# 11 instead of 25 products of zeros at TensorE's start in an attention and expert layer on eight cores

### What does this kernel compute?

```python
x = x + attn(layernorm(x))          # x: 8 x 512 x 256
x = x + ffn(layernorm(x))

# attn: linear attention with decay, in chunks of 64; gamma = sigmoid(decay)
v = out32 @ W_write.T               # read key: token t, write key: token t-1
inter = einsum('bde,bce->bcd', W, r) * dec_inter
S = einsum('bcd,bed->bce', r, w)
intra = einsum('bce,bed->bcd', S * M, vv)
return out + alpha * (reads @ W_read.T)

# ffn: product keys, 4 heads, 8 of 4096 experts each, beside a gated MLP
q = hidden @ Wq.T; sim = einsum('pbthn,hkpn->pbthk', q, keys)
sx, ix = top_k(sim[0], 8); sy, iy = top_k(sim[1], 8)
scores, pk = top_k(all_scores, 8)
w = silu(einsum('btd,bthkd->bthk', hidden, down)) * softmax(scores)
experts = einsum('bthk,bthkd->btd', w, up)
return silu(hidden @ Wg.T) * (hidden @ Wu.T) @ Wd.T + experts
```

### What does the change do?

One constant: the number of products in the loop at L348.

```diff
         SCORE_BANK = (4, 5, 0, 1)
         FOLD_BANK = (6, 7, 0, 1)
-        WARM_UP = 25
+        WARM_UP = 11
```

### What did one profiled run look like?

One profiled execution on the slowest core, in us unless ns is written; L12 is line 12 of the kernel. 1 busy time (PEld: TensorE's weight loads), 2 busy tenths in 40 slices (PEclk: granted clock), 3 DMA queues, 4 the chain that ended last, 5 costly groups with the idle time before them and its releaser, 6 DMA issues.

```text
span 211.8 us, 3354 instructions; the slowest of 8 cores (209.9 to 211.8 us)
## 1 busy us (share of the span) xinstructions
PE 180.3 (85%) x1218; PEld 118.3 (56%) x1218; DVE 162.0 (77%) x377; ACT 125.8 (59%) x171; POOL 84.1 (40%) x43
## 2 busy tenths in 40 slices
PE   7899799689999847979999599919999477979994
PEld 2468674334443315648543366505788366969883
DVE  0838558798999999999740799999999999996100
ACT  2495695898478999459899489447635141243000
POOL 0130000077527997944146276626408330412400
PEclk9998889999888996999999979985999999999999
DMA  5999991099600110001120000101000012020000
GB/s 126 293 336 330 337 323 62 12 277 288 220 2 0 31 50 21 0 0 39 28 73 14 0 0 3 41 10 45 7 0 3 12 37 53 3 74 28 25 3 25
DMA packets 6209, 17.11 MB, mean 81 GB/s; under 512 B 1584, under 2 KB 2992, under 8 KB 4784
## 3 DMA queue, kind: packets, MB, share of 16 engines
q1 hardware_dynamic: 6048, 16.62, 26.0%
q10 hardware_dynamic: 144, 0.26, 0.4%
HBM read 13.73 MB, written 0.52 MB: 67 GB/s over the span
## 4 chain that ended last, share of the span: by engine, by line
DVE 37%; PE 15%; issue 9%; ACT 6%; DMA 1%; SPq 1%; POOL 1%; DVEq 0%; ACTq 0%
PE psum L538 9%; DVE late L1088 6%; PE psum L342 5%; DVE embs L284 4%; DVE scaled L1102 4%; DVE small L1052 4%; DVE late L992 2%; DVE scaled L1088 2%; DVE one_hot L1061 2%; DVE small L963 2%; ACT scaled L574 2%; DVE late L1003 1%; ACT zone L695 1%; DVE small L1057 1%; ACT embs L574 1%
## 5 line engine op out<-in xcount | busy, mean ns | idle before, releaser
L1240 POOL TENSOR_TENSOR embs<-scaled,embs 128x1024 f16<-128x1024 f32 x16 | 38.6, 2416 | 31.8 <-ACT embs L574 31.7
L342 PE MATMUL psum<-small,embs 128*128 128x512 f16 x192 | 46.5, 396 | 0.8 <-ACT zone L695 0.8
L538 PE MATMUL psum<-embs 128*128 128x256 f16 x384 | 43.4, 273 | 3.5 <-POOL embs L284 3.1
L538 PEld LDWEIGHTS psum<-embs 128*128 128x128 f16 x384 | 37.1, 98 | 8.3 <-issue 3.8
L574 ACT ACTIVATE embs<-scaled 128x1024 f16<-128x1024 f32 x22 | 23.3, 1057 | 22.6 <-DVE scaled L1088 12.3
L342 PEld LDWEIGHTS psum<-small,embs 128*128 128x128 f16 x192 | 19.0, 102 | 23.2 <-issue 3.3
L524 PE MATMUL psum<-one_hot 128*128 128x128 f16 x256 | 19.2, 232 | 11.1 <-ACT small L574 4.5
L524 PEld LDWEIGHTS psum<-one_hot 128*128 128x128 f16 x256 | 17.8, 117 | 14.2 <-issue 8.0
L695 ACT ACTIVATE zone<-psum,small 128x512 f32<-128x512 f32 x32 | 21.2, 680 | 7.4 <-PE psum L342 7.4
L342 PE MATMUL psum<-small,late 128*128 128x512 f16 x96 | 24.0, 414 | 0.8 <-POOL late L1234 0.5
L574 ACT ACTIVATE embs<-late 128x512 f16<-128x512 f32 (+2 forms) x20 | 12.5, 631 | 16.5 <-DVE late L1088 16.5
(11 more groups left out here) (149 smaller groups left out, 290.1 us busy)
## 6 DMA issues: line engine op xcount, KB each, us to landing
embs<-in_down SPq DMA_DIRECT2D x4, 1024.0 KB, 20.6
embs<-in_up SPq DMA_DIRECT2D x4, 1024.0 KB, 11.3
one_hot<-small SPq DMA_DIRECT2D x32, 64.0 KB, 2.0
zone<-in_wg SPq DMA_DIRECT2D x1, 1024.0 KB, 9.3
zone<-in_wu SPq DMA_DIRECT2D x1, 1024.0 KB, 11.9
zone<-in_wd SPq DMA_DIRECT2D x1, 1024.0 KB, 14.2
zone<-in_wq SPq DMA_DIRECT2D x1, 512.0 KB, 7.7
late<-small SPq DMA_DIRECT2D x16, 32.0 KB, 1.9
```

Of the source, the lines that this page charges most:

```text
L342: last = pe.matmul(dst, stat(s, k), mov(m, k), start=(n == 0), stop=(n == 3 * ks - 1))
L538: last = pe.matmul(bank(UP_BANK[c % 2])[:, 0:D], g_s[:, c % 2, m, i, :], up_w(w, i), start=(i == 0 and (m, w) == HALVES[0]), stop=(i == NI ...
L1240: pool.tensor_tensor(parts[:, m, 1], scaled[:, m % NSCALED], parts[:, m, 0], ALU.subtract).then_inc(sem("emb_lo"), 1)
```

### What were the times without the change?

| | |
|---|---|
| time, median of 3 runs | 213.57 us (213.48 to 213.78) |
| the profiled execution: its time; span of its slowest core | 213.58 us; 211.8 us (core 5) |
| spans of the eight cores | 209.9 to 211.8 us |
| TensorE busy; weight loads | 180.3 us (85%); 118.3 us |
| VectorE, ScalarE, GpSimd busy | 162.0, 125.8, 84.1 us |
| chain that ended last, by engine | VectorE 37%, TensorE 15%, issue 9%, ScalarE 6% |

### What happened to the run time?

The edit cost 1.3% of the run time.

| | before (25 products) | after (11 products) |
|---|---|---|
| time, median | 213.59 us (213.39 to 213.78) | 216.34 us (five of six 216.11 to 216.43, one 222.04) |
| ratio | | 1.0126, interval 1.0112 to 1.0140, without the 222.04 |
| profiled execution: time; slowest span | 213.58; 211.8 us (core 5) | 216.02; 214.1 us (core 1) |
| spans of the eight cores | 209.9 to 211.8 us | 209.9 to 214.1 us |
| TensorE, VectorE, ScalarE busy | 180.3, 162.0, 125.8 us | 179.7, 162.1, 125.8 us |

The kernel is slower by 2.75 us, 1.3%. The engines' busy times hardly differ: TensorE lost 14 products and is busy for nearly the same time.

The account below looks back on a forecast made before the run. The early products bind nothing but set TensorE's clock; from 42 us a nearly full VectorE passes delays on. 213.57 + 1.2 x 2/3 = 214.4 us, less 0.1 for the later lower-clock stretch, gave 214.3 us, range 213.2 to 215.3.

Parts of the forecast that it names:

- Removing the products frees nothing: Start of TensorE: the 25 products of zeros end at 8.56 us, before the transposes' input at 9.34; removing 14 saves nothing.
- Eleven products still reach the point where the clock comes up, and end near 5.3 us: Start of TensorE: clock rises to 2.4 GHz near 4.65 us, within 11 products; then idle 4.0 us instead of 0.78.
- A pause of 3.15 us leaves the clock up, one of 4.55 does not, so 4.0 us is likely to lose it: Before the transposes: the new 4.0 us pause lies nearer the later 4.55 us one, so TensorE falls to 1.2 GHz.
- Three microseconds at 1.2 GHz, 1.5 us lost: Transposes, attention fold and start of the scores run at 1.2 GHz for about 3 us, losing 1.5 us.
- The scores absorb 0.3, and a third of the rest is absorbed before 42 us: Scores end slightly before needed, so 1.2 us arrives; ScalarE waits up to 40 us absorb a third, leaving 1.2 x 2/3.
- The spell at 0.81 of the clock, from 16 to 32 us, begins later and gives back 0.1 us: The stretch at about 0.8 of the clock, from 16 to 32 us, may begin later, taking 0.1 us off.
- The strongest way to the other side: Later lower-clock stretch wins TensorE 0.8 us, the pause costs nothing: about 213.0 us; chance of over 0.2% faster 0.15.

### Why was the prediction wrong?

The direction was right, and so was the kind of loss, TensorE's clock at the start of the real work; the size was not: 214.3 us was forecast, 216.34 measured, outside the range of 213.2 to 215.3. The main cause is that clock. With 25 products of zeros all eight cores ran the transposes in about 1.05 us and the attention fold in 1.9 to 2.0; with 11, six of eight ran the fold in 2.75 to 3.6 us, and the three slowest reached the gated MLP 2.3 to 2.5 us later than before. The two cores on which both groups stayed at full speed lost nothing. That 1.2 GHz at that point is worth this much is shown apart from the change: with one product the clock was down on all eight cores and the time rose by 1.0%; with 21 products, on one chip and one die, the stretch from the first transpose to the MLP took 35.1 to 35.3 us against 35.9 to 37.4 with 11. Over the whole kernel, on cores that no lower clock of 0.81 held back, spans were 209.8 us in the mean with 21 products, 210.0 with 25 and 211.7 with 11 on one chip, and 209.8 with 18, 209.9 with 25 and 211.6 with one on another. When the same 11 products began 2.7 us later and ended at the transposes, the fold took 1.89 us on all eight cores; the total of that kernel, 221.16 us, came with a clock of 0.81 and does not say what the start is worth.

Step by step:

- *Removing the products frees nothing.* Right for the chain of work: TensorE waits for the normalised input. Its busy time fell by only 0.6 us (180.3 to 179.7), although the 14 products had taken 3.2 us: most of that came back as transposes and fold at half speed.
- *Eleven products still reach the point where the clock comes up, and end near 5.3 us.* This step failed. It was read from one core, where by the spacing of the weight loads eight products ran slowly (the prediction says nine). The same profile holds the other seven. The load that starts the long group of quick ones marks the rise of the clock; here it is on the earliest core, 3, and the latest, 6:

```profile
3.79 3.82 PEld L349 LDWEIGHTS psum<-small 128*128 128x128 f16 x18 [0.28 <-issue]
6.78 2.31 PEld L349 LDWEIGHTS psum<-small 128*128 128x128 f16 x11 [0.28 <-issue]
```

So the eight cores had between 6 and 13 products at 0.43 us, and the rise came between 3.8 and 6.8 us. With 11 products five of the eight ran all of them at 0.43 us and ended them at 6.1 us. Three of these five still ran the transposes at full speed, so there the clock came up afterwards; two (cores 2 and 7) did not have it before the last products of the fold. The pause before the transposes was therefore 2.1 to 3.4 us and not the 4.0 of the prediction, and what hurt was in part a clock that had never risen. The Trainium skill ("TensorE: Matmul & The Clock Gate", section "What's actually happening") says that the same kernel starts with a varying number of slow products, as 6, 11 or 14; the 6 to 13 here agree.
- *A pause of 3.15 us leaves the clock up, one of 4.55 does not, so 4.0 us is likely to lose it.* The conclusion held; the evidence was a single draw. On the other seven cores of the same profile the pause of 3.15 us, from about 164 us, cost the clock too (4.2 to 4.5 us for 24 products instead of 2.78). With 11 products the clock of the slowest core fell some 2.6 us after the last product of zeros, one core that had idled 2.28 us lost it within the first real work, and one that had idled 2.27 kept it.
- *Three microseconds at 1.2 GHz, 1.5 us lost.* This term was mis-sized. On the slowest core the clock was down from 8 to 14.8 us. Transposes and fold took 1.94 + 3.62 instead of 1.06 + 1.89 us, 2.6 us more, and at the end of the scores, counted from the first transpose, 2.9 us were lost.
- *The scores absorb 0.3, and a third of the rest is absorbed before 42 us.* The first was small but of the right kind: of 2.9 us lost, 2.4 reached the residual add. The third was wrong: of those 2.4, 2.3 were still there at the first product of the gated MLP. The waits that end on ScalarE gave next to nothing back.
- *The spell at 0.81 of the clock, from 16 to 32 us, begins later and gives back 0.1 us.* Right in kind. On core 0 the clock from 16 to 18 us was 0.84 before and 1.00 after, and the two cores that kept their clock gained 0.4 us up to the MLP (35.5 to 35.1, 36.3 to 35.9); that the later spell is the whole reason is not shown. The Trainium skill (the same page, section "Seeing it yourself") tells of a limiter at 13/16 of the clock, within about 5 to 20 us of a third core of a die starting dense matmuls. The 0.81 is this ratio, and it came some 7 us after the first transposes; that it is this limiter, no run here separates.
- *The metric.* The sum was made for one core. The time is that of the slowest of eight, and the chance that at least one of them starts cold is far above that of any one. From the start of the transposes to the end of the span cores 1, 2 and 7 took 205.3, 204.8 and 204.6 us with 11 products and 201.9, 201.7 and 201.5 before, 3.1 to 3.4 us more. Of that, 2.3 to 2.5 us arose before the MLP and 0.6 to 1.1 behind it. The cores that lost the clock in a pause of 2.53 us near 121 us took 147.9 to 148.4 us from the MLP to the last long run of products, the others 147.3 to 147.6. One core of eight lost it there before and five with 11 products; in other profiles with 1 or 11 products it was none and one or two, so whether the change makes this likelier is open.

The strongest way to the other side, a gain because the 0.81 comes later while the pause costs nothing, is what cores 0 and 3 show up to the MLP. It did not set the time, because six others did.

### What carries over to other kernels?

A warm-up on TensorE is judged by the state in which it hands over, on every core. Here the latest rise of the clock came 6.8 us from the start, not at the 4.65 of the core on the page. Warm-ups of 18 and 21 products, which ended from 6.6 us on, cost nothing in the spans of cores 0 to 3; one of 11, which ended by 6.1, cost as much as one of a single product. This does not make the shortest safe warm-up the best choice: on a chip where 25 products had no core at 0.81 of the clock in seven executions, 18 products had two to four such cores in each of six, at 219 to 220 us, and the later 11 products six to eight in each of four, at 220 to 221. Why is open, and no kernel here was clearly faster than the one with 25. A clock event seen on one core is one draw; look for the same pause on all cores, and in the durations of unchanged instructions rather than in the clock column, before taking a rule from it. Where all cores must finish, put the worst core's loss in the sum, and let delays ahead of a saturated engine pass in full unless a row shows the slack: of 2.9 us lost at the end of the scores, 2.3 arrived at the MLP.

### What did the runs show of the hardware that was not expected?

- The length of a pause alone does not say whether the clock is lost. Ahead of the transposes it was lost around pauses of 2.00 and 2.28 us and kept over pauses of 2.09, 2.27 and, after 18 products, 2.67 us; in one execution the same pause of 3.15 us lost it on seven cores and kept it on one.
- After it was lost or had not come up, real products did not bring it back for up to six microseconds (from 8.84 to 14.8 us on the slowest core).
- The granted clock reads 1.00 while the engine runs at 1.2 GHz from the start of an execution (products of 0.43 us), until the first change is recorded: on core 2 with 11 products it read 1.00 until nearly 18 us, with transposes of 1.94 and a fold of 3.62 us.
- The lower clock of 0.81 from about 14 us to the end depended on the chip: with 25 products seven runs on one chip took 212.35 us in the median and seven on another 219.7. On one chip it also went with the kernel: none of 7 executions with 25 products had such cores, 2 of 5 with one product, 6 of 6 with 18, and 4 of 4 with the later 11. On the other it was 7 of 7 with 25, 6 of 6 with 21, 5 of 5 with the later 11, and 2 of 4 with 11 begun at once. On these two chips the kernels whose real work began at 1.2 GHz had it in 4 of 9 executions; on the chip of the main comparison one of six times with 11 products (222.04 us) looks like it and none of six with 25. Whether a cold start keeps it away is a question that these few runs raise and do not settle.
